# Attention scores with an added mask: the row maximum taken over 1024 columns at once instead of two times 512

### What does this kernel compute?

```python
h = jnp.maximum(_layernorm(x, axis=-1), 0.0)             # x: 2048 x 256
q = jnp.einsum('nd,hdk->hnk', h, Wqs)                    # 8 heads, 64 columns each
k = jnp.einsum('nd,hdk->hnk', h, Wks)
v = jnp.einsum('nd,hdk->hnk', h, Wvs)
scores = jnp.einsum('hqk,hmk->hqm', q, k) * kd ** (-0.5)
scores = scores + 0.01 * eye - 1e16 * (1.0 - adj)        # 8 x 2048 x 2048
att = jax.nn.softmax(scores, axis=-1)
x = x + jnp.einsum('hqm,hmk,hko->qo', att, v, Wo)
h = jnp.maximum(_layernorm(x, axis=-1), 0.0)
x = x + (dis[:, None] * adj * dis[None, :]) @ h @ W.T + b
```

### What does the change do?

Each maximum job of VectorE becomes one instruction over both banks. It waits until both matmuls of the job are done (`2 * n + 2`), writes one column of `cmax` instead of two, and adds 2 to `aux_done` when it ends, so that both banks are handed back at that moment. The increment of `max_begun`, a semaphore on which nothing waits, goes. TensorE's code stays as it is: it waits for `2 * n - 1` before bank 0 and for `2 * n` before bank 1, which now both become true together. The closing reduction of `cmax` reads half as many columns.

```diff
-        cmax = sb("cmax", [P, 2, NT, N // QB], fp32)
+        cmax = sb("cmax", [P, 2, NT, N // HALF], fp32)
...
-                    for c in range(2):
-                        quarter = 2 * half + c
-
-                        dve.wait_ge(aux_ready, 2 * n + 1 + c)
-                        if in_loop:
-                            dve.sem_inc(max_begun, 1)
-                        v.tensor_tensor_reduce(out=junk[:, c * QB:(c + 1) * QB], in0=aux_ps[:, c, :],
-                                               in1=rows[:, quarter * QB:(quarter + 1) * QB],
-                                               scale=1.0, scalar=-3e38, op0=ALU.add, op1=ALU.max,
-                                               accum_out=cmax[:, par, t, quarter:quarter + 1]).then_inc(aux_done, 1)
+                    dve.wait_ge(aux_ready, 2 * n + 2)
+                    v.tensor_tensor_reduce(out=junk[:, :], in0=aux_flat, in1=rows[:, half * HALF:(half + 1) * HALF],
+                                           scale=1.0, scalar=-3e38, op0=ALU.add, op1=ALU.max,
+                                           accum_out=cmax[:, par, t, half:half + 1]).then_inc(aux_done, 2)
```

### What does the profiler show before the change?

One profiled execution on the slowest core, in us unless ns is written; L12 is line 12 of the kernel. 1 busy time (PEld: TensorE's weight loads), 2 busy tenths in 40 slices (PEclk: granted clock), 3 DMA queues, 4 the chain that ended last, 5 costly groups with the idle time before them and its releaser, 6 DMA issues.

```text
span 965.1 us, 21910 instructions
## 1 busy us (share of the span) xinstructions
PE 859.3 (89%) x8038; PEld 519.1 (54%) x8164; DVE 768.7 (80%) x1776; ACT 622.6 (65%) x617; POOL 304.4 (32%) x155
## 2 busy tenths in 40 slices
PE   2677899989998999899989998899999998987898
PEld 2434455555555555555555555455555565765455
DVE  7899988888888888778887887888888866788522
ACT  5677477757775777467756774677567786764310
POOL 0000234323332443233433342333333344543100
PEclk9789999999999999999999999999999998999999
DMA  9887123303330333023312340133123330000001
GB/s 283 312 293 311 45 98 115 123 19 110 110 130 5 109 111 126 9 88 110 119 37 88 110 132 26 67 131 110 46 71 127 110 127 2 1 1 2 1 22 65
DMA packets 34506, 94.12 MB, mean 98 GB/s; under 512 B 8928, under 2 KB 15968, under 8 KB 32352
## 3 DMA queue, kind: packets, MB, share of 16 engines
q1 hardware_dynamic: 34400, 92.68, 28.5%
HBM read 82.18 MB, written 10.49 MB: 96 GB/s over the span
## 4 chain that ended last, share of the span: by engine, by line
issue 41%; POOL 22%; PE 13%; DVE 3%; ACT 2%; POOLq 0%; ACTq 0%; DVEq 0%
POOL work L412 22%; PE aux_ps L1065 2%; PE scores_ps L1111 2%; PE scores_ps L1130 1%; PE acc_ps L1111 1%; PE aux_ps L1111 1%; PE acc_ps L1020 1%; PE scores_ps L1001 1%; PE scores_ps L1002 1%; PE scores_ps L1003 1%; PE aux_ps L1053 1%; PE acc_ps L1022 1%; ACT work L490 1%; ACT work L486 1%; DVE hT L769 0%
## 5 line engine op out<-in xcount | busy, mean ns | idle before, releaser
L412 POOL TENSOR_TENSOR work<-work 128x1024 f16<-128x1024 f32 x128 | 278.8, 2178 | 446.6 <-ACT work L490 446.6
L486 ACT ACTIVATE work<-scores_ps 128x1024 f32<-128x1024 f32 x256 | 262.1, 1024 | 216.6 <-PE scores_ps L1003 132.6
L660 DVE CUSTOM_DVE_ANT_0 junk<-aux_ps,mask_row 128x512 bf16<-128x512 f32 x464 | 301.7, 687 | 59.9 <-PE aux_ps L955 54.8
L490 ACT ACTIVATE work<-work 128x1024 f16<-128x1024 f32 x256 | 271.0, 1058 | 24.4 <-ACT work L486 1.4
L1020 PE MATMUL acc_ps<-values,work 128*128 128x129 f16 x2048 | 222.4, 223 | 8.8 <-DVE o_sum L717 6.7
L1022 PE MATMUL acc_ps<-values,work 128*128 128x65 f16 x2048 | 214.7, 195 | 0.0
L1020 PEld LDWEIGHTS acc_ps<-values,work 128*128 128x128 f16 x2048 | 188.8, 99 | 35.3 <-issue 9.7
L1001 PE MATMUL scores_ps<-packs 128*128 128x512 f16 x512 | 196.5, 384 | 10.1 <-issue 6.0
L1022 PEld LDWEIGHTS acc_ps<-values,work 128*128 128x128 f16 x2048 | 185.2, 99 | 28.7 <-issue 1.4
L1002 PE MATMUL scores_ps<-packs 65*128 65x512 f16 x512 | 197.0, 385 | 0.0
L955 PE MATMUL aux_ps<-packs 128*128 128x512 f16 x512 | 168.7, 386 | 31.6 <-DVE cmax L660 24.8
(11 more groups left out here) (130 smaller groups left out, 710.9 us busy)
## 6 DMA issues: line engine op xcount, KB each, us to landing
mask_row<-mask_rows SPq DMA_DIRECT2D x112, 512.0 KB, 3.3
heads_out<-in_adj_dram SPq DMA_DIRECT2D x16, 1024.0 KB, 7.9
mask_rows<-packs SPq DMA_DIRECT2D x12, 512.0 KB, 5.0
work<-in_x_dram SPq DMA_DIRECT2D x4, 512.0 KB, 5.5
mask_rows<-mask_row SPq DMA_DIRECT2D x4, 512.0 KB, 6.8
packs<-in_x_dram SPq DMA_DIRECT2D x1, 2048.0 KB, 9.7
out_dram<-packs SPq DMA_DIRECT2D x16, 128.0 KB, 1.7
work<-in_L_gnn_Wqs_dram SPq DMA_DIRECT2D x2, 256.0 KB, 6.4
```

Source lines behind the costliest of these rows:

```text
L412: g.tensor_tensor(prob_lo(s), prob(s), prob_hi(s), ALU.subtract).then_inc(lo_pool, 1)
L486: a.activation(prob(s), sc_flat(s), ACT.Exp).then_inc(exp_done, 1)
L490: a.activation(prob_hi(s), prob(s), ACT.Copy).then_inc(hi_done, 1)
L660: v.tensor_tensor_reduce(out=junk[:, c * QB:(c + 1) * QB], in0=aux_ps[:, c, :], in1=rows[:, quarter * QB:(quarter + 1) * QB], scale=1.0, s ...
```

### How fast was the old version?

| what | value |
|---|---|
| median of 3 runs | 961.7 us (959.12 to 970.28) |
| span of the profiled execution | 965.1 us |
| TensorE (PE) busy, whole span | 859.3 us, 89% |
| VectorE (DVE) busy, whole span | 768.7 us, 80% |
| ScalarE (ACT) busy, whole span | 622.6 us, 65% |
| PE, DVE, ACT busy between 410 and 510 us | 94.16, 84.22, 68.33 us of 100 |
| granted TensorE clock between 410 and 510 us | 0.97 of full speed |

### What was predicted before the run?

Over the heads TensorE and VectorE together were taken to bound the kernel, 94% and 84% busy. Lost overlap of +18 us less 6 to 9 us saved gave about +10 us: 971 us, range 955 to 989 us.

### Faster or slower?

New time over old: 1.054, so slower.

The changed kernel takes 1017.5 us (median of 4 runs, 1016.76 to 1019.39). Against the kernel before that is a ratio of 1.054 with a 95% interval of 1.0496 to 1.0583: slower by 5.4%. The kernel before ran beside it in 959.1 to 970.3 us, with a median of 960.4 us, so the two medians are 57.1 us apart. The profiled spans are 965.1 us before and 1017.6 us after.

A forecast was written before the change was run, and what follows sets the result against it.

The forecast's parts named there:

- What the instruction saves: VectorE's 256 maximum jobs: 1.15 us each instead of 1.22, 18 us of VectorE time, 6 to 9 us counted.
- What one meeting costs: Adjacent maximum jobs: both fills follow the drain, 0.23 us more on TensorE; VectorE stands about 0.5 us instead of 0.1.
- How many jobs meet it: Maximum jobs paying the lost overlap by halves: about 80 of 256, making 18 us on TensorE.
- mostly off the path: The 100 cases where VectorE was early: it starts 0.2 us later, mostly without lengthening the kernel.
- +18 and 6 to 9 back: Whole kernel: 18 us lost on TensorE, 6 to 9 us of saved VectorE time returned, about +10 us.
- The other side: Waits absorbed by ScalarE's or TensorE's slack, saved VectorE time shortens buffer waits: about 953 us; chance 0.17 for over 1% faster.

The follow-up runs named there:

- first four experiments: Kernel before with halves tied at both ends, 1031.2 us; with late start only, 1000.3; with late release only, 996.0; with wide instruction in the pipeline only, 989.1.

### Why was the prediction wrong?

The direction, slower, was right; 971 us with a range of 955 to 989 us was forecast, and the time was 1017.5 us. The main cause of the measured loss is that both banks are taken together and handed back together, so that the fills and the drain of one buffer follow each other instead of overlapping: with the two narrow instructions kept and only their start and release tied, the kernel took 1031.2 us against 963.1 of the kernel before in the same runs. The forecast had this mechanism and a sum that was far too small for it: about 80 meetings at 0.23 us, 18 us. Inside the pipeline alone the tie cost 46.8 us, and ahead of it another 18.6 us, for which the sum had no term of its own.

**What the instruction saves: right, and its share of the result too low.** It was put at 1.15 us instead of 1.22 us a job, 18 us of VectorE time. Measured: 1.15 us, and VectorE's busy time fell by 17.6 us. The forecast counted only a third to a half of it, 6 to 9 us; going from the tied narrow pair to the tied wide instruction gave 13.7 us back. In the steps of the pipeline with maximum jobs it gave 19.5 us, while the stage ahead of the pipeline ended about 5 us later. The Trainium skill, page "VectorE: DVE Perf Modes", section "The TRN2 errata — SBUF-src ops pay a fixed extra latency per instruction", prices an instruction that reads PSUM and writes SBUF at 120 cycles plus one per element at 0.96 GHz; joining two would by that save an estimated 125 ns. This case's durations give somewhat more for that fixed part, 2 × 687 − 1223 = 151 ns, but here consecutive instructions overlap (one half starts 0.61 us after another that takes 0.69), and only 0.07 us a job came back as VectorE time.

**What one meeting costs: the mechanism right, its price too low.** The forecast was 0.23 us more on TensorE and a stand of about 0.5 us on VectorE between adjacent jobs instead of 0.1, and its sum charged the 0.23. Measured between adjacent jobs of the pipeline, VectorE's stand was 0.49 us on average before (the 0.1 was read from one of the few short ones), 0.97 with the two narrow instructions tied at both ends and 0.94 with the wide one; where the clock is low it reached 1.32 us. So it grew by 0.48 us with the tie. The steps of the pipeline grew by a like amount: a head is worked off in 32 steps, and of steps 6 to 30, which hold nearly all maximum jobs, 16 became longer with the tie, by 0.41 us on average, nearly twice the 0.23, while the other nine stayed about as they were. The stand has two parts, the start that waits for the second bank and the release that withholds the first, and the forecast described mainly the second. Alone, the late start costs 37 us (1000.3 us) and the late release 33 us (996.0 us), against 963.1 us.

**How many jobs meet it: this step failed too.** "About 80 jobs of 256" was taken from the 80 idle times of TensorE before a fill. Of these, 39 lie ahead of the pipeline and 41 in it, at 34 jobs. But the jobs without such a wait paid too. VectorE had stood waiting for TensorE at 97 of the 224 jobs of the pipeline, the cases that the forecast called "mostly off the path". Take the time from the start of one job's fills to the start of the next one's, in the traces of the kernel before and of the one with the tie. The 92 intervals inside a head that end at such a job grew by 19.2 us together, and the 34 that end at a job for which TensorE had waited by 17.5 us; the 91 others grew by 10.0 us. Counted from maximum to maximum it is 33.6, 22.0 and −8.9 us. By either count VectorE's early jobs carry a large part of the 46.8 us, and the jobs that the sum had in mind cost 0.5 to 0.65 us each instead of 0.23. With the wide instruction 27.3 of the 46.8 us stayed. The sum had +18 and 6 to 9 back for the whole kernel.

**A whole stage was left out.** The first head prepares its 32 maxima ahead of the pipeline, with little between fill and drain. The forecast treated them as 32 of 256. The trace before the change would have told: from 46 to 103 us VectorE was busy 52.16 of 57 us (third value; the line gives the window and its length, then PE, PEld, DVE, ACT and POOL busy, granted clock, DMA share and GB/s), and it stood only 2.7 us for fills.

```profile
46.00:103.00 57.00, 42.42 (x298) 21.95 (x300) 52.16 (x177) 41.22 (x37) 1.80 (x1) 0.91 0.75 282
```

```profile
DVE junk L660 <- PE aux_ps L955: 2.7, 3, 1.1
```

After the change, in the same stage, now from 46 to 126 us:

```profile
DVE junk L655 <- PE aux_ps L949: 24.4, 31, 1.3
```

VectorE set the pace of that stage before, so what it now stands there the kernel pays: the first exponential came 23.5 us later, nearly half of the loss of 52.5 us between the two profiled spans. With a second buffer for the wide instruction in this stage, and both banks still taken and handed back together, it came 25.2 us earlier than in the changed kernel, at 101.4 us.

**The clock was not in the sum.** TensorE's granted clock was 0.91 from 46 to 103 us before and 0.73 after, in a stage where TensorE, from 50 to 59 us, works 1.03 us and stands 1.44 us in turn. Two fills take 1.03 us there and 0.61 us at the full level, and VectorE waits for the longer ones. The kernel before had the low level too, 0.55 from 52 to 56 us, and VectorE was still busy 3.87 of these 4 us, because the fills were hidden. With spare matmuls in the stands of the changed kernel the clock was 0.96 and the stage 6.3 us shorter, so the clock is the smaller part of the 23.5 us. The Trainium skill, page "TensorE: Matmul & The Clock Gate", section "A second HAM failure mode: psum-queue depth-cycling", describes short stands between groups of matmuls, as banks are cycled, that make the clock go up and down between its two levels; this trace agrees, with 0.65 to 0.84 in the windows of that stage.

**The other side.** That the saved VectorE time would shorten every wait, to 953 us, did not happen: waits for fills grew by 83 us against 17.6 us saved. Only where the fills were hidden again did the wide instruction cost nothing: with two buffers the first stage ended 1.7 us before the unchanged one.

### What carries over to other kernels?

Joining two instructions over two banks also joins two hand-overs. Before it, ask how long the reader stands from the end of one drain to the start of the next, over all pairs of jobs and not in one, and price the join at what it adds to that stand, also where it is the reader that waits today. Here a fixed cost saved on one engine was small against that, except where a second buffer kept the filler ahead.

Price each stage by its own waits. A short stage in which one engine hardly ever stands takes nearly the whole of every wait added to it, and a producer that then works in bursts may lose its clock as well, as it did here.

### What did the runs show of the hardware that was not expected?

The level of the clock also moved the pipeline, in a place that the change doesn't touch. In steps 4 and 5 of a head TensorE stands some 2.3 us for the values to be drained. Windows over these two steps in two heads of the kernel with two buffers in the first head (columns as above):

```profile
213.25:221.20 7.95, 5.63 (x43) 3.46 (x43) 5.39 (x5) 4.16 (x4) 0.77 (x1) 0.79 0.01 2
313.03:319.44 6.41, 4.09 (x43) 2.49 (x43) 5.39 (x5) 4.16 (x5) 0.27 (x1) 1.00 0.00 0
```

The same two steps with the same instructions take 6.4 us at a granted clock of 1.00 and 8.0 us at 0.79. In the profiled executions this fell on five of seven heads before the change, on six of seven after it, and on one of seven in the two kernels whose first head was quick again (the wide instruction inside the pipeline only, and the wide one with two buffers in the first head). That is the 8 us by which these two came out lower than the split of the loss had promised (46.3 and 46.4 us against 54.4). What decides whether the clock falls after such a stand stays open: no run varied it alone, the kernel before had a quick first head and five slow heads too, and with the clock held up in the first head all seven were slow. Executions of one kernel differ as well: in the runs beside the first four experiments the kernel before had a span of 960.4 us at a mean granted clock of 0.977 and one of 971.2 us at 0.968, and the kernel with spare matmuls one of 1004.5 us at 0.980 and one of 1012.7 us at 0.970. So one traced execution of a kernel can't tell which number of slow heads belongs to it.
